# Routed tokens of a mixture of experts in tiles of 128 and of 64

**Profiler page.** How to read it: one execution, slowest core, us unless ns; L and a number is a source line. 1 busy time by engine, 2 the same in 40 slices (tenths; PEclk the granted TensorE clock), 3 DMA queues, 4 the chain that set the end, 5 groups by cost and what they waited for, 6 DMA issues and landing times.

```text
span 678.9 us, 15256 instructions
## 1 busy us (share of the span) xinstructions
PE 630.4 (93%) x4993; PEld 364.7 (54%) x4993; DVE 471.1 (69%) x1035; ACT 374.6 (55%) x692; POOL 177.4 (26%) x205
## 2 busy tenths in 40 slices
PE   0799899999988999999988999999999999999995
PEld 0244444444433444444434477776776777767772
DVE  4888987768774555678878399878855655555553
ACT  1667646669886777677756224656543334233331
POOL 2234443222210000003325244000122544353422
PEclk9899999999999999999999999999999999999999
DMA  8999980984868887777678966994396878678651
GB/s 347 418 420 416 419 333 3 226 209 151 243 196 277 261 272 276 261 224 239 214 256 261 198 181 168 237 230 126 73 198 146 182 197 187 187 177 191 167 137 32
DMA packets 107552, 151.67 MB, mean 223 GB/s; under 512 B 64735, under 2 KB 64735, under 8 KB 103393
## 3 DMA queue, kind: packets, MB, share of 16 engines
q1 hardware_dynamic: 91728, 117.74, 57.9%
q0 software_dynamic: 6960, 20.99, 10.6%
q10 hardware_dynamic: 8800, 12.09, 6.2%
HBM read 119.57 MB, written 19.16 MB: 204 GB/s over the span
## 4 chain that ended last, share of the span: by engine, by line
PE 56%; issue 28%; DVE 6%; DMA 6%; POOL 3%; ACT 0%; POOLq 0%; DVEq 0%; SPq 0%; ACTq 0%
PE bank L1626 20%; PE bank L1654 19%; DMA region<-in_adj_t 6%; PE bank L1503 5%; PE bank L1504 5%; PE bank L1505 5%; DVE region L1086 2%; DVE region L1082 1%; POOL rb L692 1%; POOL hb L699 1%; DVE region L1110 1%; DVE work L1106 1%; PE bank L1639 0%; DVE work L1341 0%; DVE work L1351 0%
## 5 line engine op out<-in xcount | busy, mean ns | idle before, releaser
L1654 PE MATMUL bank<-region,work 128*128 (+1 forms) x624 | 141.2, 379 | 1.9 <-DVE work L1351 1.9
L966 ACT ACTIVATE work<-work 128x512 f32<-128x512 f32 x78 | 48.5, 621 | 146.8 <-DVE work L1341 146.8
L1503 PE MATMUL bank<-zreg,work 128*128 (+1 forms) x256 | 97.8, 382 | 9.9 <-DVE work L1272 7.2
L1626 PE MATMUL bank<-zreg,region 128*128 128x128 f16 x1728 | 100.9, 219 | 0.0
L1626 PEld LDWEIGHTS bank<-zreg,region 128*128 (+1 forms) x1728 | 98.2, 98 | 4.5
L1504 PE MATMUL bank<-zreg,work 128*128 (+1 forms) x256 | 97.8, 382 | 0.0
L1505 PE MATMUL bank<-zreg,work 128*128 (+1 forms) x256 | 97.8, 382 | 0.0
L1503 PE MATMUL bank<-region,work 128*128 128x512 f16 x192 | 74.1, 386 | 25.4 <-DVE region L1110 25.3
L1654 PEld LDWEIGHTS bank<-region,work 128*128 128x128 f16 x624 | 58.9, 97 | 67.2 <-issue 4.3
L836 ACT ACTIVATE junk<-work 128x512 f16<-128x512 f32 x116 | 72.8, 627 | 24.8 <-DMA work<-in_w 17.8
L1351 DVE SCALAR_TENSOR_TENSOR work<-work 128x512 f16<-128x512 f32 x78 | 53.5, 692 | 39.4 <-ACT work L973 39.2
(11 more groups left out here) (163 smaller groups left out, 912.3 us busy)
## 6 DMA issues: line engine op xcount, KB each, us to landing
work<-in_w SPq DMA_DIRECT2D x58, 512.0 KB, 4.4
region<-in_adj SPq DMA_DIRECT2D x16, 1024.0 KB, 10.7
region<-in_adj_t SPq DMA_DIRECT2D x16, 1024.0 KB, 7.5
work<-in_adj_t SPq DMA_DIRECT2D x32, 384.0 KB, 4.4
zreg<-s_scratch SPq DMA_DIRECT2D x24, 256.0 KB, 4.3
xb<-in_w SPq DMA_DIRECT2D x10, 512.0 KB, 4.3
zreg<-in_x SPq DMA_DIRECT2D x4, 1024.0 KB, 9.8
h_scratch<-hb POOLq DMA_DIRECT2D x16, 256.0 KB, 4.1
```

What stands on the lines that cost most here:

```text
L966: nc.scalar.activation(h1[:, cols], pre[:, cols], ACT.Silu).then_inc(h1_ok, 1)
L1503: nc.tensor.matmul(dst, a_hi, b_hi, start=start, stop=False, skip_group_check=True)
L1626: last = nc.tensor.matmul(ps_h[b][f // 4][:, (f % 4) * P:(f % 4 + 1) * P], w, ht[n % RING][:, c:c + P], start=(f % 4 == 0 and d == 0 and h ...
L1654: last = nc.tensor.matmul(ps_y[b][:, :].rearrange("p (d c) -> p d c", d=DB), h1hl[:, b, h, f * P:(f + 1) * P], w, start=(f == 0 and h == 0 ...
```

**Starting point.**

| | before |
|---|---|
| time, median of 3 (lowest to highest) | 681.33 us (680.94 to 681.48) |
| time of the profiled execution | 680.55 us |
| its span | 678.9 us |
| TensorE busy in the span | 630.4 us, 93% |
| VectorE, ScalarE, GpSimd busy | 471.1, 374.6, 177.4 us |
| 590 to 620 us, in the routed tiles: TensorE, VectorE, ScalarE, GpSimd busy, of 30 us | 30.00, 17.40, 10.15, 12.13 us |
| the same stretch: granted clock, mean share of the 16 DMA engines | 1.00, 0.76 |

**Reference program.**

```python
def ref(x, adj, ...):
    x = x + gnn(layernorm(x), adj, adj)        # two products with a normalized 2048 x 2048 matrix
    h = layernorm(x) * ln_gamma + ln_beta
    shared_out = silu(h @ bit_quant(shared_w1).T) @ bit_quant(shared_w2).T      # 512 -> 1024 -> 512
    probs = softmax(h @ router_w.T)            # 8 experts
    top_prob, top_idx = max(probs), argmax(probs)
    h1 = silu(einsum('btd,efd->ebtf', h, bit_quant(expert_w1)))
    eo = einsum('ebtf,edf->ebtd', h1, bit_quant(expert_w2))
    routed_out = einsum('ebtd,bte->btd', eo, one_hot(top_idx) * top_prob)       # one expert for each token
    return x + shared_out + routed_out
```

**Change tried.** The routed tokens are cut into pieces of 64. 16 tiles take two pieces of one expert, and 7 tiles take one piece. Tile n is such a half tile where (n - 16) % 3 == 2 and fewer than 7 came before it: tiles 18, 21, 24, 27, 30, 33 and 36. In a half tile the high and the low part of 64 tokens stand beside each other in one operand of 128, so it has 32 matmuls of 128 columns and 8 of 512; VectorE adds the two halves of the first sums, and ScalarE moves the lower half of the second sums to the partitions of the upper. Its gathers of h and its transposes still move 128 rows; base rows, scale and output move 64. VectorE has more small steps in the routing, to number the pieces and the tiles. The loops over routed tiles on ScalarE and VectorE are written out.

```diff
@@ -58,7 +58,10 @@
 STEPS = len(Y_GROUPS) * NT // MACROS
 IDLE = 8
 MIXED = 4
-ROUTED_TILES = N // P + E - 1
+HALF_TILE = P // 2
+FULL_TILES = N // P
+HALF_TILES = E - 1
+ROUTED_TILES = FULL_TILES + HALF_TILES
 TILES = NT + ROUTED_TILES
 BASE_W = D + 1
 SLOTS_W = 4
...
@@ -339,6 +348,22 @@
         LATE_FROM = 2 * CHUNKS - LATE_MACROS * STEPS
         LATE_TILE = 4
         S2_FROM = (CHUNKS - 32, 0, 0)
+
+        def is_half(n):
+
+            return n >= NT and (n - NT) % 3 == 2 and (n - NT) // 3 < HALF_TILES
+
+        def nth_half(n):
+
+            return (n - NT) // 3
+
+        def rows_of(n):
+
+            return slice(0, HALF_TILE) if is_half(n) else slice(0, P)
+
+        def halves_of(b):
+
+            return h1hl[:, b, 0, :].rearrange("p (f h t) -> p f h t", f=FB, h=2)
 
         def slot_count(n, b):
...
@@ -737,12 +770,14 @@
                                         in_offset=tokens(n)).then_inc(hrow_got[n % SLOTS], 16)
 
             def gather_base(n):
-                pool.indirect_dma_start(out=base_t[:, n % 2, :], out_offset=None, in_=base_dram,
-                                        in_offset=tokens(n)).then_inc(base_got[n % 2], 16)
+                rows = rows_of(n)
+                pool.indirect_dma_start(out=base_t[rows, n % 2, :], out_offset=None, in_=base_dram,
+                                        in_offset=tokens(n, rows)).then_inc(base_got[n % 2], 16)
 
             def scatter(n):
                 pool_wait(y_ok, n + 1)
-                pool.indirect_dma_start(out=out, out_offset=tokens(n), in_=o_t[:, n % 2, :], in_offset=None,
+                rows = rows_of(n)
+                pool.indirect_dma_start(out=out, out_offset=tokens(n, rows), in_=o_t[rows, n % 2, :], in_offset=None,
                                         bounds_check=N - 1, oob_is_err=False).then_inc(out_stored[n % 2], 16)
...
@@ -972,6 +1007,26 @@
                     act.wait_ge(h1_ok, 2 * n + half + 1)
                     nc.scalar.activation(h1hl[:, b, 0, cols], h1[:, cols], ACT.Copy, scale=U_SCALE).then_inc(h1hi_ok, 1)
 
+            def half_tile(n, b):
+
+                for half in range(2):
+                    act.wait_ge(pre_ok, 2 * n + half + 1)
+                    act.wait_ge(h1lo_ok, 2 * n + half - 1)
+                    cols = slice(half * 512, half * 512 + 256)
+                    nc.scalar.activation(h1[:, cols], pre[:, cols], ACT.Silu).then_inc(h1_ok, 1)
+                    act.wait_ge(m2_ok, n - 1)
+                    act.wait_ge(h1_ok, 2 * n + half + 1)
+                    nc.scalar.activation(halves_of(b)[:, half * 4:half * 4 + 4, 0, :],
+                                         h1[:, cols].rearrange("p (f t) -> p f t", f=4), ACT.Copy,
+                                         scale=U_SCALE).then_inc(h1hi_ok, 1)
+
+            def fold(n, b):
+
+                act.wait_ge(m2_ok, n + 1)
+                act.wait_ge(y_ok, n - 5)
+                nc.scalar.activation(xb[0:HALF_TILE, b, :], ps_y[b][HALF_TILE:P, :], ACT.Copy,
+                                     scale=1.0 / U_SCALE).then_inc(fold_ok, 1)
+
             def shared_store(n, b):
                 act.wait_ge(y_ok, n + 1)
                 act.dma_start(base_dram[ds(n * P, P), 0:D], base_t[:, b, 0:D]).then_inc(y_stored[b], 16)
...
@@ -1020,10 +1075,14 @@
             tile(NT, 0, 2)
             shared_store(NT - 1, 1)
             tile(NT + 1, 1, 2)
-            with act.Fori(NT // 2 + 1, TILES // 2) as i:
-                for b in range(2):
-                    tile(2 * i + b, b, 2)
-            tile(TILES - 1, 0, 2)
+            act.wait_ge(pads_stored, 32)
+            for n in range(NT + 2, TILES):
+                if is_half(n):
+                    half_tile(n, n % 2)
+                else:
+                    tile(n, n % 2, 2)
+                if is_half(n - 1):
+                    fold(n - 1, (n - 1) % 2)
 
         @block.vector
         def _(dve):
...
@@ -1384,6 +1443,39 @@
                     nc.vector.scalar_tensor_tensor(out=o_t[:, b, :], in0=scaled, scalar=base_t[:, b, D:D + 1],
                                                    in1=base_t[:, b, 0:D], op0=ALU.mult, op1=ALU.add).then_inc(y_ok, 1)
 
+            def half_tile(n, b, u):
+
+                for half in range(2):
+                    dve.wait_ge(m1_ok, n + 1)
+                    dve.wait_ge(h1_ok, 2 * n + half - 1)
+                    sums = pre[:, half * 512:half * 512 + 256].rearrange("p (f t) -> p f t", f=4)
+                    parts_ = ps_h[b][half][:, :].rearrange("p (f h t) -> p f h t", f=4, h=2)
+                    scales = s1[:, ds(u * FB + half * 4, 4)].rearrange("p (f a) -> p f a", a=1)
+                    chained(nc.vector.tensor_reduce(sums, parts_.rearrange("p f h t -> p f t h"), AX_X, ALU.add),
+                            sum_seq, 2 * nth_half(n) + half + 1)
+                    nc.vector.tensor_tensor(sums, sums, scales.to_broadcast([P, 4, HALF_TILE]), ALU.mult).then_inc(pre_ok, 1)
+                for half in range(2):
+                    dve.wait_ge(h1hi_ok, 2 * n + half + 1)
+                    whole = h1[:, half * 512:half * 512 + 256].rearrange("p (f t) -> p f t", f=4)
+                    hs = halves_of(b)[:, half * 4:half * 4 + 4, :, :]
+                    nc.vector.scalar_tensor_tensor(out=hs[:, :, 1, :], in0=whole, scalar=U_SCALE, in1=hs[:, :, 0, :],
+                                                   op0=ALU.mult, op1=ALU.subtract).then_inc(h1lo_ok, 1)
+
+            def half_output(n, b):
+
+                rows = rows_of(n)
+                dve.wait_ge(m2_ok, n + 1)
+                dve.wait_ge(fold_ok, nth_half(n) + 1)
+                dve.wait_ge(s2_in[b], slot_count(n - NT, b) + 16 + 16 * b)
+                dve.wait_ge(base_got[b], slot_count(n - NT, b) + 16)
+                dve.wait_ge(out_stored[b], slot_count(n - NT, b))
+                whole, scale, rest = xb[rows, b, :], s2bc[rows, b, :], base_t[rows, b, :]
+                chained(nc.vector.scalar_tensor_tensor(out=whole, in0=ps_y[b][rows, :], scalar=1.0 / U_SCALE, in1=whole,
+                                                       op0=ALU.mult, op1=ALU.add), fold_seq, nth_half(n) + 1)
+                chained(nc.vector.scalar_tensor_tensor(out=scale, in0=whole, scalar=rest[:, D:D + 1], in1=scale,
+                                                       op0=ALU.mult, op1=ALU.mult), y_seq, n + 1)
+                nc.vector.tensor_tensor(o_t[rows, b, :], scale, rest[:, 0:D], ALU.add).then_inc(y_ok, 1)
+
             def shared_tile(n, r, routes=(), between=()):
 
...
@@ -1429,43 +1521,72 @@
             turn_s2(2, 2 * CHUNKS)
 
             dve.wait_ge(cnt_ok, 1)
-            rs_(nc.vector.tensor_scalar(til[:, 0, :], ps_cnt[:, NT, :], float(P - 1), None, ALU.add))
-            rs_(nc.vector.tensor_copy(tili[:, 0, :], til[:, 0, :]))
-            rs_(nc.vector.tensor_scalar(tili[:, 1, :], tili[:, 0, :], 7, None, ALU.logical_shift_right))
-            rs_(nc.vector.tensor_copy(til[:, 1, :], tili[:, 1, :]))
-            rs_(nc.vector.tensor_tensor(ahead_of, til[:, 1:2, :].to_broadcast([P, E, E]), before[:, :, :], ALU.mult))
-            rs_(nc.vector.tensor_reduce(til[:, 2, :], ahead_of, AX_X, ALU.add))
-            rs_(nc.vector.tensor_scalar(til[:, 0, :], til[:, 2, :], float(P), None, ALU.mult))
-
-            rs_(nc.vector.tensor_tensor(sel[:, :, :], ps_cnt[:, 0:NT, :], til[:, 0:1, :].to_broadcast([P, NT, E]),
-                                        ALU.add))
+            HALF_BITS = 6
+            over, pairs, halves, pairs_before, halves_before, first_row, end_row, to_half, single_from = (
+                til[:, i, :] for i in range(9))
+            rs_(nc.vector.tensor_scalar(over, ps_cnt[:, NT, :], float(HALF_TILE - 1), None, ALU.add))
+            rs_(nc.vector.tensor_copy(tili[:, 0, :], over))
+            nc.vector.tensor_scalar(tili[:, 1, :], tili[:, 0, :], HALF_BITS + 1, None, ALU.logical_shift_right)
+            rs_(nc.vector.tensor_scalar(tili[:, 2, :], tili[:, 0, :], HALF_BITS, None, ALU.logical_shift_right))
+            rs_(nc.vector.tensor_copy(til[:, 1:3, :], tili[:, 1:3, :]))
+            nc.vector.tensor_tensor(ahead_of, til[:, 1:2, :].to_broadcast([P, E, E]), before[:, :, :], ALU.mult)
+            rs_(nc.vector.tensor_tensor(ahead_halves, til[:, 2:3, :].to_broadcast([P, E, E]), before[:, :, :], ALU.mult))
+            nc.vector.tensor_reduce(pairs_before, ahead_of, AX_X, ALU.add)
+            rs_(nc.vector.tensor_reduce(halves_before, ahead_halves, AX_X, ALU.add))
+            nc.vector.tensor_scalar(first_row, pairs_before, float(P), None, ALU.mult)
+            nc.vector.tensor_scalar(end_row, pairs, float(P), None, ALU.mult)
+            rs_(nc.vector.scalar_tensor_tensor(out=single_from, in0=pairs_before, scalar=-2.0, in1=halves_before,
+                                               op0=ALU.mult, op1=ALU.add))
+            rs_(nc.vector.scalar_tensor_tensor(out=to_half, in0=single_from, scalar=-float(HALF_TILE), in1=first_row,
```

(141 more changed lines are left out.)

**Outcome.** Run time went down by 1.5%.

| | before | after |
|---|---|---|
| time, median (lowest to highest) | 681.40 us (680.94 to 685.14) | 670.89 us (670.26 to 671.48) |
| span of the profiled execution | 678.9 us | 669.9 us |
| 590 to 620 us: VectorE busy, mean share of the DMA engines | 17.40 us, 0.76 | 19.69 us, 0.82 |

The ratio is 0.9846, with an interval of 0.9819 to 0.9873: 10.5 us faster. The forecast was 662 us; the measured time lies above its range of 657 to 669 us. TensorE still counts as busy for 29.77 of the 30 us from 590 to 620 us, so its busy time does not show what went wrong; the starts of its stages do.

What follows compares the result with a forecast made beforehand. The prediction took TensorE to bound the routed tiles: 681.3 us, less 24.6 for seven half tiles, plus 2.8 for waits on VectorE and 2.5 for the routing, gave 662 us, range 657 to 669 us.

Steps and rivals of the forecast that it cites:

- The direction and its cause: Routed tiles: TensorE bounds them without gaps at 7.02 us a tile, so the kernel gets faster, chance 0.95.
- The step that failed: Half tiles on TensorE: half the matmuls, 3.51 us each, so seven remove 24.6 us.
- The wait for VectorE: Second full tile around a half tile: VectorE about 1.2 us late, costing 0.4 us per half tile, 2.8 us in all.
- The routing: Tiles 12 and 13: about twenty more small VectorE steps push their low parts late, costing 2.5 us.
- The DMA engines: Routed tiles: share rises from 0.76 to about 0.85, staying covered by the transposes' lead of several tiles.
- The rival: Half tiles: nothing covers their chain, 4.1 us each, 29 us in all; about 688 us with routing; slower had chance 0.03.

Runs made afterwards that it cites:

- the interleaved kernel: Kernel after, with half tiles' products interleaved with full tiles' products and all 23 unit numbers read ahead: 676.17 us, ratio 0.9950.
- the kernel with the plain order: Kernel after, matmul order kept, with all 23 unit numbers read ahead during the second products of tiles 14 and 15: 675.77 us, ratio 0.9941.

**Why the prediction was wrong.**

**The direction and its cause were right.** TensorE sets the pace of the routed tiles, and seven tiles with half the matmuls made the kernel 10.5 us faster (681.4 to 670.9 us, ratio 0.9846, interval 0.9819 to 0.9873). The forecast was 19.3 us less.

**The step that failed: "a half tile has half the matmuls of each kind at unchanged sizes, so it should take 3.51 us."** The count of matmuls halves; the work of TensorE's sequencer does not. Every weight address of a routed tile is computed from the register that holds the expert's number. A full tile has 40 such steps for 80 matmuls, since the high and the low part share their weights; a half tile has 40 for 40. The steps start 0.124 us apart, and a matmul of 128 columns takes 0.056 us. On top stands one read of the next expert's number for each tile, 0.69 us of the sequencer. That is 5.7 us a tile, hidden under 7.02 us of matmuls in a full tile and not under 3.51 us in a half tile. What a full tile leaves over doesn't pay for it: the sequencer was only 1.8 us ahead when a half tile's first product began, its 32 steps take 4.1 us, and the product took 2.6 us in place of 1.79. The half tile's second product, with a read in it, took 2.0 us in place of 1.73, and the full first product behind it 4.0 us in place of 3.57. A round of two full tiles and a half one took 19.2 us, not 17.55 us. Seven rounds lose 11.5 us. The forecast was 8.9 us too low: these 11.5 us, less 2.8 us that it had set aside for a wait for VectorE that did not come.

**What of it is the reads, and what the address steps.** With the experts' numbers read in 6 groups, in full tiles only and without the bounds step behind each, the same kernel took 661.9 us and its rounds 18.07 us in the mean. In the kernel before the same grouping changed nothing (ratio 0.9995, interval 0.9978 to 1.0011), so the reads cost time only next to half tiles. Moving just the one read out of the half tile gave 664.8 us. So about 1.1 us of the 1.65 us lost in a round go with the reads, and 1.3 us in rounds without any read; whether fewer reads or the missing bounds step gives what the place doesn't was not separated. With all numbers read ahead the sequencer was 2.4 us and not 1.8 us ahead of a half tile's first product, which then took 2.1 us and not 2.6. The 0.3 us that still stand above 1.79 us are not the address steps' alone (see the next paragraph). The address steps are what makes the reads dear: they use up the time in which the sequencer could get ahead again. With constant weight addresses in the half tiles and all reads kept, the kernel took 665.4 us. That this pace is the sequencer's was also shown in the kernel before: a second address step for each pair of matmuls of the first products, and one more read, took them from 3.57 to 7.52 us and the kernel from 681.3 to 771.8 us. That the half tile's operand lies in two pieces costs nothing: with one piece the time was 670.9 us.

**The wait for VectorE, priced at 0.4 us for each half tile.** The mechanism and its price are right and were covered up. In the kernel after the slower stages gave VectorE the time it needs, and only the last tile waited, 1.23 us where it was 0.88 us before. With constant weight addresses in the half tiles, the seven first products took 2.5 us more in all than 7 x 1.79 us, 0.36 us each, and the profile marks waits for the low parts of 0.57 and 0.69 us in two of them. In the kernel with grouped reads the same edit gained nothing (661.9 us both times), and the waits were 0.4 to 0.9 us in three of seven. Where no wait is marked there, VectorE's second low part ends 1.87 us after the half tile's first product starts, and the next product starts at 2.01 us; with the address steps it is 2.01 to 2.1 us. The two limits lie side by side, and taking the address steps away leaves VectorE's.

**The routing, priced at 2.5 us.** The first routed tile starts 2.65 us later after the first matmul of the expert stage than it did. Two waits for VectorE in tiles 12 and 13 are 1.2 us of it. The other part, a wait of 1.05 us for the transposed tokens, was not foreseen, and it is not a fixed price: among the profiled executions with the same routing steps it was 0 in the four kernels in which TensorE's reads were grouped or one of them moved, and 0.27, 1.92 and 2.36 us in three others; it was 0.55 us in a kernel with the routing of before. Without it the first routed tile starts about 1.4 us later than before. That 2.65 us came so near to the forecast 2.5 us is in part luck. What sets this wait stays open: moving the steps that number the tiles showed no gain on its own (ratio 0.9851 against 0.9846), and together with grouped reads it ended 1.7 us higher.

**The DMA engines** were forecast at a share of about 0.85 and showed 0.82 between 590 and 620 us. No routed tile after the first waited for them.

**The rival, slower at 688 us** because nothing covers the half tile's chain on VectorE and ScalarE, did not happen: but for the last tile the kernel after shows no wait for that chain, which has the full products around it to run under.

**What to carry to other kernels.**

When a tile shrinks, list what is done once for each tile or for each weight address, and not only the matmuls. If weights are picked by a register, count the sequencer's steps in each stretch and set them, at the spacing that the trace shows, beside the matmul time: here a full tile's first product has one step of 0.124 us for two matmuls of 0.056 us, which is already a little more than they last, and is kept whole only because the sequencer gets ahead under the long matmuls of the second product, by 1.9 to 2.1 us in the kernel before. With one step for each matmul, or a read in a short stage, it no longer gets far enough ahead. So compare the sums over a whole tile, and ask how far ahead the sequencer is where the short stage begins. Take reads of registers out of the short stages first, and read several values at once.

**What the runs showed of the hardware.**

- A sequencer step that computes a weight address is recorded with 46 ns, but its starts are 124 ns apart, and 32 of them take 4.1 us with the longer ones about every eighth time. The duration in the trace is not the cost; the spacing is. With one step for each of 64 matmuls of 128 columns their product took 7.52 us, 0.118 us each.
- One read of a number from SBUF into TensorE's registers is recorded with 0.30 us and the next address step starts 0.69 us after it; behind most other reads of the kernel after it is 0.64 to 0.70 us. With all twenty-three ahead, in two rows of twelve and eleven, they came 0.63 to 1.16 us apart. A read of a group of numbers without the bounds step held up the next address step by 0.39 to 0.40 us in three of six cases, and by 0.83 to 1.61 us in the others. The Trainium skill, page "DMA: Bandwidth & Descriptors", section "Latency and other measured facts", gives a floor of about 600 ns for a tensor_load, without saying from where to where. TENSOR_LOAD is the name of the read here: its record is half of that, and the delay up to the next step is near it.
- In a full tile's first product the matmuls of 128 columns follow each other at 3.57 us / 64 = 55.8 ns at a granted clock of 1.00, the 2.4 GHz level. The Trainium skill, page "TensorE: Matmul & The Clock Gate", section "Wait — 56ns, not 53.3ns?", states 55.6 ns for them back to back; the trace agrees where the sequencer is far enough ahead. Behind a half tile it was only 0.5 us ahead, and the same 64 matmuls took 4.0 us, 62.5 ns each.
- With all 23 reads ahead TensorE stood idle 0.8 to 1.2 us between the first pairs of matmuls, and the granted clock was 0.74 from 500 to 520 us, against 1.00 from 480 to 500 us; from 508 to 516 us it was 0.50, the 1.2 GHz level. In the interleaved kernel it was also 0.83 from 520 to 540 us, and 1.00 in the kernel with the plain order.
